# Causal mask added by bf16 matmuls into the scores' PSUM, and the softmax of the self-attention rewired around it, in a three-stage decoder layer

**Profile.** The page is one execution under the profiler, slowest core; times in us unless marked ns, Lnnn a source line. Parts: engine busy times, 40 slices in busy tenths (PEclk is TensorE's granted clock), DMA queues, the critical chain, the costliest instruction groups (busy, mean ns, idle before and its releaser), DMA issues. The chain is left out here.

```text
span 3464.8 us, 71201 instructions
## 1 busy us (share of the span) xinstructions
PE 3319.6 (96%) x23223; PEld 2965.4 (86%) x23223; DVE 1802.8 (52%) x4504; ACT 1756.4 (51%) x4492; POOL 1247.4 (36%) x1745
## 2 busy tenths in 40 slices
PE   5999999988999999999999599999999999999997
PEld 4888888877899998999889589899998889898987
DVE  4788888866666665666666432422233442424332
ACT  2777777766666665666666332422233442424331
POOL 3666666643444444444444201211111122122121
PEclk8999999989999999999999799999999999999999
DMA  2011111121100110101100321411122441414320
GB/s 87 25 36 36 36 36 36 36 110 62 44 30 36 42 42 30 36 30 42 42 30 25 110 72 49 151 54 52 54 96 97 145 151 54 145 54 151 121 78 38
DMA packets 97811, 225.87 MB, mean 65 GB/s; under 512 B 7776, under 2 KB 8032, under 8 KB 97760
## 3 DMA queue, kind: packets, MB, share of 16 engines
q1 hardware_dynamic: 83936, 174.89, 14.4%
q0 software_dynamic: 13824, 50.34, 4.1%
HBM read 165.40 MB, written 59.80 MB: 65 GB/s over the span
## 5 line engine op out<-in xcount | busy, mean ns | idle before, releaser
L1595 ACT ACTIVATE e_hf<-e_H,e_b1cur 128x256 f32<-128x256 f32 x512 | 214.6, 471 | 907.0 <-PE e_H L50 906.4
L48 PE MATMUL e_H<-e_xh,e_w1h 128*128 128x256 f32 x2048 | 583.0, 285 | 26.0 <-DVE e_xl L1683 13.0
L1658 DVE TENSOR_TENSOR e_hl<-e_hf,e_hh 128x512 fp32r<-128x512 f32 x256 | 165.8, 689 | 835.3 <-ACT e_hh L1601 835.3
L50 PE MATMUL e_H<-e_xh,e_w1l 128*128 128x256 f32 x2048 | 582.7, 285 | 0.0
L49 PE MATMUL e_H<-e_xl,e_w1h 128*128 128x256 f32 x2048 | 582.6, 284 | 0.0
L48 PEld LDWEIGHTS e_H<-e_xh,e_w1h 128*128 128x128 f32 x2048 | 396.0, 193 | 33.9 <-issue 15.9
L48 PE MATMUL e_Y<-e_w2h,e_hh 128*128 128x512 f32 x1024 | 401.0, 392 | 3.6 <-DVE e_hl L1658 3.1
L49 PE MATMUL e_Y<-e_w2l,e_hh 128*128 128x512 f32 x1024 | 400.5, 391 | 0.0
L49 PEld LDWEIGHTS e_H<-e_xl,e_w1h 128*128 128x128 f32 x2048 | 396.0, 193 | 4.6
L50 PE MATMUL e_Y<-e_w2h,e_hl 128*128 128x512 f32 x1024 | 398.8, 389 | 0.0
L50 PEld LDWEIGHTS e_H<-e_xh,e_w1l 128*128 128x128 f32 x2048 | 395.8, 193 | 0.0
(11 more groups left out here) (213 smaller groups left out, 8449.7 us busy)
## 6 DMA issues: line engine op xcount, KB each, us to landing
e_raw<-in_L_ffn_W_dram SPq DMA_DIRECT2D x64, 1024.0 KB, 7.2
e_xraw<-x2T SPq DMA_DIRECT2D x32, 512.0 KB, 3.2
e_acc<-x POOLq DMA_DIRECT2D x32, 512.0 KB, 4.1
x<-e_acc POOLq DMA_DIRECT2D x32, 512.0 KB, 3.2
out_dram<-e_res POOLq DMA_DIRECT2D x32, 512.0 KB, 3.2
a_xs<-in_x_dram SPq DMA_DIRECT2D x17, 512.0 KB, 3.5
x<-c_acc SPq DMA_DIRECT2D x17, 512.0 KB, 2.8
x2T<-c_outT SPq DMA_DIRECT2D x17, 512.0 KB, 2.9
```

Source lines behind the costliest of these rows:

```text
L48: pe.matmul(out, sh, mh, start=first, stop=False)
L50: return pe.matmul(out, sl, mh, start=False, stop=last)
L1595: last = act.activation(hf[j][:, a, :], H_ps[2 * (c % 2) + j][:, a * L:(a + 1) * L], ACT.Gelu, bias=b1cur[:, FT * c + 2 * j + a:FT * c + 2 ...
L1658: dve.tensor_tensor(hl[c % 2][:, 2 * j:2 * j + 2, :], hf[j][:, :, :], fp(hh[c % 2][:, 2 * j:2 * j + 2, :]), ALU.subtract).then_inc(s["h_lo ...
```

**Timings so far.**

- median of 3 runs: 3463.08 us (3462.1 to 3466.59)
- profiled execution, its own time: 3466.59 us
- span of the profile: 3464.8 us
- TensorE busy in the span: 3319.6 us (96%)
- VectorE / ScalarE / GpSimd busy: 1802.8 us (52%) / 1756.4 us (51%) / 1247.4 us (36%)

**Reference program.**

```
xn = layernorm(x) * ln_gamma + ln_beta
q, k, v = heads(xn @ Wq + bq), heads(xn @ Wk + bk), heads(xn @ Wv + bv)   # (16, 16 heads, 256, 32)
q, k = apply_rope(q), apply_rope(k)
scores = jnp.einsum('bhid,bhjd->bhij', q, k) / jnp.sqrt(jnp.float32(D_HEAD))
mask = jnp.tril(jnp.ones((L, L), jnp.float32))[None, None]
scores = scores * mask + (1.0 - mask) * -1000000000.0
probs = jax.nn.softmax(scores, axis=-1)
out = jnp.einsum('bhij,bhjd->bhid', probs, v)
out = out.transpose(0, 2, 1, 3).reshape(B, L, D_MODEL) @ Wo + bo
x = layernorm(x + (x + out))
```

**Modification.** The float32 mask is replaced by a 128x128 bf16 causal block and a bf16 identity. After the twelve score matmuls of each of the four heads, one more bf16 matmul a head (identity as weights, the causal block read twice as the moving operand, 256 columns) adds the mask to the two diagonal blocks in PSUM. VectorE then takes plain row maxima, two heads in one instruction, and no longer writes the scores to SBUF; ScalarE reads the scores from PSUM and writes the probabilities. For that reason TensorE's next S waits for the exponents of the group before, and no longer for its maxima. The spreading of the reciprocals goes from ScalarE to VectorE, and the reciprocals come after the maxima of the next group. The lists change with it: on TensorE and VectorE nval comes before the last nturn; in the fourth group VectorE takes all maxima and the reciprocals before V and R of the third; ScalarE's last nturn comes after the last exponents; on GpSimd ohi 1 comes before nproj 3.

```diff
--- before.py
+++ after.py
@@ -91,19 +91,19 @@
 PE1 = ([("S", 0), ("val", 1), ("nz", 0), ("nz", 1), ("pV", 3), ("pR", 3), ("nproj", 0)] + turns_of(0)
        + [("S", 1), ("py", 0), ("py", 1), ("V", 0), ("R", 0), ("nproj", 1)] + turns_of(1)
        + [("S", 2), ("nproj", 2), ("V", 1), ("R", 1), ("nproj", 3)] + turns_of(2)
-       + [("S", 3), ("nturn", 0), ("nturn", 1), ("V", 2), ("R", 2), ("nturn", 2), ("nturn", 3), ("nval", 0)] + turns_of(3))
-DVE1 = (parts_of(0, 0, 2) + [("val", 1), ("nz", 0), ("nz", 1), ("pV", 3), ("pR", 3), ("nproj", 0), ("nstat", 2)] + turns_of(0) + [("rec", 0)]
-        + parts_of(1, 0, 2) + [("py", 0), ("py", 1), ("pstat",), ("V", 0), ("R", 0), ("nproj", 1)] + turns_of(1) + [("rec", 1)]
-        + parts_of(2, 0, 2) + [("nproj", 2), ("pnorm",), ("V", 1), ("R", 1), ("nproj", 3)] + turns_of(2) + [("rec", 2)]
-        + parts_of(3, 0) + [("nturn", 0), ("nturn", 1), ("V", 2), ("R", 2)] + parts_of(3, 2) + [("nturn", 2), ("nturn", 3), ("nval", 0)]
+       + [("S", 3), ("nturn", 0), ("nturn", 1), ("V", 2), ("R", 2), ("nturn", 2), ("nval", 0), ("nturn", 3)] + turns_of(3))
+DVE1 = (parts_of(0, 0, 2) + [("val", 1), ("nz", 0), ("nz", 1), ("pV", 3), ("pR", 3), ("nproj", 0), ("nstat", 2)] + turns_of(0)
+        + parts_of(1, 0, 2) + [("rec", 0), ("py", 0), ("py", 1), ("pstat",), ("V", 0), ("R", 0), ("nproj", 1)] + turns_of(1)
+        + parts_of(2, 0, 2) + [("rec", 1), ("nproj", 2), ("pnorm",), ("V", 1), ("R", 1), ("nproj", 3)] + turns_of(2)
+        + parts_of(3, 0) + [("nturn", 0), ("nturn", 1)] + parts_of(3, 2) + [("rec", 2), ("V", 2), ("R", 2), ("nturn", 2), ("nval", 0), ("nturn", 3)]
         + turns_of(3) + [("rec", 3)])
 ACT1 = (parts_of(0, 0, 1) + [("nz", 0), ("nz", 1)] + parts_of(0, 2) + [("pV", 3)] + parts_of(0, 3) + [("split", 0), ("pohi", 3), ("split", 1)] + turns_of(0)
-        + [("spread", 0), ("nnorm", 2)] + parts_of(1, 0, 1, 2) + [("V", 0)] + parts_of(1, 3) + [("ohi", 0)] + turns_of(1)
-        + [("spread", 1)] + parts_of(2, 0, 1, 2) + [("V", 1)] + parts_of(2, 3) + [("ohi", 1)] + turns_of(2)
-        + [("spread", 2), ("nturn", 0), ("nturn", 1)] + parts_of(3, 0) + [("V", 2)] + parts_of(3, 1) + [("nturn", 2), ("nturn", 3)] + parts_of(3, 2)
-        + [("ohi", 2)] + parts_of(3, 3) + turns_of(3) + [("spread", 3)])
+        + [("nnorm", 2)] + parts_of(1, 0, 1, 2) + [("V", 0)] + parts_of(1, 3) + [("ohi", 0)] + turns_of(1)
+        + parts_of(2, 0, 1, 2) + [("V", 1)] + parts_of(2, 3) + [("ohi", 1)] + turns_of(2)
+        + [("nturn", 0), ("nturn", 1)] + parts_of(3, 0, 1) + [("V", 2), ("nturn", 2)] + parts_of(3, 2) + [("ohi", 2)] + parts_of(3, 3)
+        + [("nturn", 3)] + turns_of(3))
 POOL1 = [("base",), ("pohi", 3), ("split", 0), ("split", 1), ("nstat", 2), ("nproj", 0), ("pstat",), ("ohi", 0), ("nproj", 1), ("nproj", 2),
-         ("nproj", 3), ("ohi", 1), ("ohi", 2)]
+         ("ohi", 1), ("nproj", 3), ("ohi", 2)]
 
 RING1 = {"nz": 1, "nproj": 1, "nval": 1, "val": 1, "nturn": 1, "pV": 1, "V": 1, "pR": 1, "R": 1, "T": 1, "py": 2}
 RBANKS = 4
@@ -205,14 +205,15 @@
         halves = [[sb(f"a_w{e}{i}", [P, KT, D], F32R) for e in "hl"] for i in range(4)]
         wh, wl = [w[0] for w in halves], [w[1] for w in halves]
         bias = [sb(f"a_bias{i}", [P, D]) for i in range(4)]
-        mask = sb("a_mask", [P, L])
+        identb = sb("a_identb", [P, P], BF16)
+        causal = sb("a_causal", [P, P], BF16)
         tables = sb("a_rope", [P, 2, 2, T, D1])
         half = sb("a_half", [P, T])
         acc = sb("a_acc", [P, T, D])
         xs = sb("a_xs", [P, T, D])
 
         names = ["xs_in", "acc_in", "out_done", "stat", "rstd_ready", "z_ready", "r_ready", "r_dve", "z_hi",
-                 "turned_ready", "qk_hi", "v_hi", "v_lo", "s_ready", "max_ready", "exp_done", "sum_ready", "rec_ready", "p_hi",
+                 "turned_ready", "qk_hi", "v_hi", "v_lo", "s_ready", "max_ready", "exp_done", "rec_ready", "p_hi",
                  "low_ready", "o_hi", "o_lo", "base_ready", "stat2", "rstd2_ready", "out_ready", "own_dve", "own_pool", "stood"]
         s = {n: sem("a_" + n) for n in names}
 
@@ -252,12 +253,14 @@
             @block.gpsimd
             def _(pool):
                 pool.memset(ident[:, :], 0.0).then_inc(made, 1)
-                pool.memset(mask[:, :], 0.0).then_inc(made, 1)
+                pool.memset(identb[:, :], 0.0).then_inc(made, 1)
+                pool.memset(causal[:, :], 0.0).then_inc(made, 1)
                 pool.memset(half[:, :], -0.5)
-                pool.wait_ge(made, 2)
+                pool.wait_ge(made, 3)
                 pool.affine_select(ident[:, :], ident[:, :], [[-1, P]], ALU.not_equal, 1.0, base=0, channel_multiplier=1)
-
-                pool.affine_select(mask[:, P:L], mask[:, P:L], [[-1, P]], ALU.is_ge, MASKED, base=0, channel_multiplier=1)
+                pool.affine_select(identb[:, :], identb[:, :], [[-1, P]], ALU.not_equal, 1.0, base=0, channel_multiplier=1)
+
+                pool.affine_select(causal[:, :], causal[:, :], [[-1, P]], ALU.is_ge, MASKED, base=0, channel_multiplier=1)
 
             @block.vector
             def _(dve):
@@ -318,7 +321,7 @@
 
         probs = sb("a_probs", [P, 4, 3 * P])
         sums = sb("a_sums", [P, 2, T, 4])
-        rsum = sb("a_rsum", [P, 2, T, 4])
+        rsum = sb("a_rsum", [P, T, 4])
         rec = sb("a_rec", [P, 2, T, 4, D1])
         pTh = [sb(f"a_pTh{i}", [P, 4 * UNITS1, P], F32R) for i in range(2)]
         pTl = [sb(f"a_pTl{i}", [P, 4 * UNITS1, P], F32R) for i in range(2)]
@@ -473,9 +476,9 @@
                     kind = step[0]
                     if kind == "S":
                         g, j = step[1:]
-                        act.wait_ge(s["max_ready"], 4 * (QUADS * b + g) + j + 1)
+                        act.wait_ge(s["max_ready"], 2 * (QUADS * b + g) + j // 2 + 1)
                         for t in range(T):
-                            last = act.activation(probs[:, j, S_COL[t]], probs[:, j, S_COL[t]], ACT.Exp, scale=-1.0, bias=negmax[:, t, j:j + 1],
+                            last = act.activation(probs[:, j, S_COL[t]], S_ps[:, j, S_COL[t]], ACT.Exp, bias=negmax[:, t, j:j + 1],
                                                   accum_out=sums[:, g % 2, t, j:j + 1])
                         last.then_inc(s["exp_done"], 1)
                     elif kind == "T":
@@ -512,11 +515,6 @@
                         for i in range(2):
                             last = act.activation(low_o[high_rows[i], :], ps[high_rows[1 - i], i * L:(i + 1) * L], ACT.Copy)
                         last.then_inc(s["low_ready"], 1)
-                    elif kind == "spread":
-                        g = step[1]
-                        act.wait_ge(s["sum_ready"], QUADS * b + g + 1)
-                        act.activation(rec[:, g % 2, :, :, :], rsum[:, g % 2, :, :].unsqueeze(3).to_broadcast([P, T, 4, D1]),
-                                       ACT.Copy).then_inc(s["rec_ready"], 1)
                     elif kind in ("ohi", "pohi"):
                         g = step[1]
                         act.wait_ge(s["r_dve"], ring.freed(("pR" if kind == "pohi" else "R", g)))
@@ -557,17 +555,16 @@
                     kind = step[0]
                     ps = R_ps[ring.bank(step)] if kind in RING1 else None
                     if kind == "S":
-                        g = step[1]
-                        stand(dve, s["s_ready"], QUADS * b + g + 1, s["stood"])
-                        for j in range(step[2], step[2] + 2):
-                            for t in range(T):
-                                last = dve.tensor_tensor_reduce(probs[:, j, S_COL[t]], S_ps[:, j, S_COL[t]], mask[:, L - P * (t + 1):L], -1.0, -MASKED,
-                                                                ALU.add, ALU.min, negmax[:, t, j:j + 1])
-                            last.then_inc(s["max_ready"], 1)
+                        g, j = step[1:]
+                        dve.wait_ge(s["s_ready"], QUADS * b + g + 1)
+                        for t in range(T):
+                            last = dve.tensor_reduce(negmax[:, t, j:j + 2], S_ps[:, j:j + 2, S_COL[t]], AX.X, ALU.max, negate=True)
+                        last.then_inc(s["max_ready"], 1)
                     elif kind == "rec":
                         g = step[1]
                         dve.wait_ge(s["exp_done"], 4 * (QUADS * b + g) + 4)
-                        dve.reciprocal(rsum[:, g % 2, :, :], sums[:, g % 2, :, :]).then_inc(s["sum_ready"], 1)
+                        own_step(own, dve.reciprocal(rsum[:, :, :], sums[:, g % 2, :, :]))
+                        dve.tensor_copy(rec[:, g % 2, :, :, :], rsum[:, :, :].unsqueeze(3).to_broadcast([P, T, 4, D1])).then_inc(s["rec_ready"], 1)
                     elif kind == "T":
                         g, u = step[1:]
                         dve.wait_ge(s["p_hi"], UNITS1 * (QUADS * b + g) + u + 1)
@@ -627,9 +624,9 @@
             body(-1, FIRST_DVE1, OwnSteps())
             body(0, without(DVE1, "p"), OwnSteps(2))
             with dve.Fori(1, B - 1) as b:
```

(15 more changed lines are left out.)

**Predicted.** The prediction took TensorE to bound the self-attention (busy 490 of 500 us); 32 us of mask matmuls plus 6 us of waits, less some slack in the VectorE times, made about 35 us: 3497 us, range 3480 to 3511.

**After the run.** Run time went up by 0.94%.

| | before | after |
|---|---|---|
| median | 3462.59 us (3461.4 to 3466.59) | 3496.43 us (3492.24 to 3499.23) |
| ratio, 95% interval | | 1.0094 (1.0078 to 1.011) |
| profiled execution, its own time / its span | 3466.59 / 3464.8 us | 3493.61 / 3491.9 us |
| TensorE busy in the span | 3319.6 us | 3330.0 us |
| one sequence of the self-attention | 43.84 us | 46.21 us |

The change costs 34 us, 0.94%. The last row is read from the timeline of TensorE: the start of a sequence's first score matmul to that of the next, which repeats within 0.1 us over the 13 sequences averaged. It is the best measure here: the kernel runs 16 such sequences, and the stages behind the self-attention do the same work as before. The 2.37 us a sequence would make 38 us; the first sequence loses only 1.17 us (45.86 after, 44.69 before), and the medians are 34 us apart.

What follows compares the result with a forecast made beforehand.

Steps and rivals of the forecast that it cites:

- TensorE bounds the stage: Self-attention: TensorE is busy 490 of 500 us at full clock, VectorE 405 and ScalarE 373.
- relief of the other two: Work taken off VectorE and ScalarE helps only by removing TensorE's waits for V, about 14 us at most.
- The price of the mask matmuls: On TensorE, 64 groups of four 256-column matmuls, 0.12 us apart: 30 us, perhaps 32 with the switch to the full array.
- the strongest case for "no change": bf16 mask matmuls cost half of 0.12 us and all 14 us of waits vanish: 3464 us; chance within 0.2%: 0.05.
- The waits: TensorE's waits in the self-attention go from 0.9 to about 1.3 us a sequence, plus 6 us in all.
- The old wait of 0.91 us before nval: TensorE's once-a-sequence wait for VectorE's V goes, since nval now needs only the bank of the second nturn.
- The one at R: New TensorE wait before the third R, for VectorE's maxima, nturn steps, reciprocal and spreading: 1.2 us.
- The one at the next score matmuls (S): The last nturn, now just ahead of T and the next S, may add 0.1 to 0.2 us.

**Why the prediction was right, and where two of its terms were off.**

The prediction said 3497 us, slower, for 3496.43 us measured. It had two causes, the mask matmuls on TensorE and longer waits of TensorE, and the runs show both. But it priced the first too high and the second too low and had no term for a third, smaller one, and the errors cancelled: that the number came within 1 us is luck.

**The main cause.** TensorE sets the time of the self-attention, and the change gives it more to do and later data. The largest part is one wait. The reciprocals of the third group's row sums, which TensorE needs to scale that group's result, are taken by VectorE behind all maxima of the fourth group; with that step alone moved ahead of them, the changed kernel takes 3478.71 us in place of 3496.43, and its sequence 44.89 us in place of 46.21. That is 18 of the 34 us. The mask matmuls are the next: added alone to the kernel before they make it 3480.66 us against 3462.36, 18 us more; but taken out of the changed kernel whose reciprocals were moved they give back only 9 us (3469.35). The 7 us that are then left over the kernel before (3462.61) come with the new softmax.

**TensorE bounds the stage, and relief of the other two is worth nothing: right.** ScalarE's busy time fell from 373 to 325 us in 500, and even with neither mask matmuls nor late reciprocals the new kernel stays 7 us above the old one. VectorE's fell only from 405 to 392: the plain maxima of four heads take 1.9 us where masking and maxima took 2.2, and the spreading that it took over from ScalarE uses up most of the difference.

**The price of the mask matmuls, given as 0.5 us a group, 32 us in all: the mechanism right, the size off.** A bf16 matmul of 256 columns starts 0.11 us after the one before it, like the fp32r ones from which the price was taken; that half precision would make it cheaper was the strongest case for "no change", and it does not. Four more of them cost 0.42 to 0.45 us in every group. But the first four cost 0.36, perhaps because part of the gap between the row-tiled scores and the next full-array matmul, there before as well, now lies under them; and in the fourth group 0.3 us of them fell into a time in which ScalarE was not ready for V (the probabilities times the values) anyway. Alone they cost 18 us, not 32.

**The waits, given as 0.9 to 1.3 us a sequence, 6 us in all: foreseen by place and cause, too small in size.** The old wait of 0.91 us before nval (the next sequence's values) went, as forecast. The one at R (the turning of the reciprocals) is 1.38 us, forecast 1.2: half of the maxima, two splits of 1.3 us together, the other half and then the reciprocals follow each other on VectorE, and

```profile
337.59 0.29 DVE L567 COPY a_rec<-a_rsum 128x256 f32<-128x256 f32 x1 [0.15 <-DVE a_rsum L566]
```

is the end of that chain, 3.7 us after VectorE was through with the turned probabilities (T). The one at the next score matmuls (S), behind the last nturn (the turning of the next sequence's queries and keys), is 0.48 us, forecast 0.1 to 0.2. Together that is 0.95 us a sequence more than before, or 15 us. This was the mis-sized term: the nturn moved next to S has its whole way (TensorE, ScalarE, VectorE, and back) in front of TensorE, with only T between.

**What was not seen: the causes do not add.** By the timelines 1.42 us of masks and 0.95 us of waits make the 2.37 us. But leaving the masks out of the changed kernel gave nothing at all (3497.56 us), since TensorE then waits 0.3 us longer in the fourth group and its clock falls in half of the sequences; the sequences in which it does not fall are 0.66 us shorter. Moving the reciprocals and leaving the masks out gave 3469.35 us.

**What had no term: the cost of the new softmax itself.** What remains there over the kernel before, 6.7 us, arises in the first two groups of a sequence. In the first group it is a wait of 0.20 us for VectorE's low half of the next sequence's normalized rows (z), which comes 0.4 us later because the exponents, and the steps behind them, start later. From the turning of the probabilities to the next scores TensorE takes 1.40 us as before, so it is not the binding of the scores to the exponents. How much of the delay is the spreading on VectorE and how much the maxima of two heads at a time was not tried apart, and for the 0.33 us of the second group the trace names no wait.

**What to carry to other kernels.**

Where one engine is busy 98% of a stage (490 of 500 us here), price a change first by what it adds to that engine, at the pitch of neighbouring matmuls, and then by the order of small steps on the others: one reciprocal of 8 columns put behind 3.1 us of other work (334.18 to 337.25 us) cost as much (18 us) as 256 matmuls added alone. A wait in the trace is slack only as far as something other than the waiting engine's own last result ends it; follow it back one more step before counting on it (0.3 of 0.91 us here). And a run that leaves a suspect out can show nothing if the time goes into the next wait, so take it out where there is no such wait, or add it alone to the kernel before.

**What the runs showed of the hardware that was not expected.**

With the mask matmuls left out of the changed kernel, TensorE's clock fell behind a wait of 1.64 to 1.67 us in 7 of 14 sequences; with them in, it fell behind none of 1.38 us. In one case it had been busy 38.05 of the 38.60 us ahead of the wait and was then granted 0.50 (1.2 GHz) for some 3 us; such a sequence took 1.55 us longer than those that kept the clock. By the Trainium skill's page "TensorE: Matmul & The Clock Gate", section "HAM oscillation — how this bites in real kernels", a wait for data can throttle an engine that was at full speed. The trace agrees in that, but the waits of the page's example last 3 to 5 us, and 1.65 us was enough here in half of the cases. As the other half had waits of the same length, the length alone does not decide it.

VectorE's copy that spreads the reciprocals (SBUF to SBUF, 128x256 float32) takes 0.29 us as a rule, but 0.92 to 0.97 in 15 of 64 cases of the kernel after. In the kernel after, a long one beside GpSimd's own work:

```profile
313.97 1.72 POOL L426 TENSOR_TENSOR a_turn_sin<-a_biased,a_rope 128x256 f32<-128x256 f32 x2
314.05 0.93 DVE L567 COPY a_rec<-a_rsum 128x256 f32<-128x256 f32 x1
```

GpSimd's two instructions take 0.85 and 0.90 us, and the copy ends 0.16 us after the first of them, so it seems to have stood until that was done. The Trainium skill's page "SBUF — State Buffer", section "Who interferes with whom", says that a copy in a two-port mode and a GpSimd instruction exclude each other for a whole instruction; the durations agree, but no run here took GpSimd's work away to test it. When ScalarE did the spreading it took 0.42 us each time. A step is not only moved between engines, then, but also into another engine's way.
